# An adaLN transformer block on one core: setup loads reordered, a stack load issued earlier, an extra staging buffer at the start of the FFN

## The chip, the cores and the metric

The kernel runs on one core of one Trainium2 chip. The metric is the time of one execution on the device in microseconds (us); lower is better. The core has five engines with a queue each: TensorE (PE: matmuls, and PEld for its weight loads), VectorE (DVE), ScalarE (ACT), GpSimd (POOL) and SyncE (SP, which here only issues DMAs; ScalarE issues some too). The engines are tied together by semaphores that the kernel sets by hand.

## The reference

```python
mod = (_silu(L0_c) @ L0_wmod).reshape(2, 6, 1, -1)
sa, ca, ga, sb, cb, gb = (mod[:, 0], ..., mod[:, 5])
ga, gb = sign(.) * max(abs(.), 0.25)
h = _layernorm(x) * (1 + ca) + sa                  # x: (2, 1024, 512)
# attention: q, k, v = h @ wq.T, h @ wk.T, h @ wv.T; 16 heads of 32; rope(q), rope(k)
# causal softmax(q k^T / sqrt(32)) v, then @ wo.T
x = x + ga * attention(h)
h = _layernorm(x) * (1 + cb) + sb
x = x + gb * ((silu(h @ w_gate.T) * (h @ w_up.T)) @ w_down.T)      # hidden size 2048
```

All data are float32. Every large product is made of three matmuls on parts: high by high, high by low and low by high, where the high part is a rounded copy and the low part is the rest.

## The kernel before

The 2048 tokens are 16 tiles of 128; tiles 0 to 7 are batch 0. The program has one stream for each engine, and the order in a stream is the order in which the code calls its helpers.

**Setup.** SP loads `c_sb`, x tiles 0 and 1, the rope tables `cos_sb` and `sin_sb`, x tiles 2 and 3, then `wmod_sb` (2 MB, the weights of the first two modulation rows) and three parts of `wqkv_st` (1 MB each). VectorE computes the moments of a tile (`norm1`, `moments`), ScalarE its standard deviation (`std_of`, L909), VectorE normalises it (L1188), and TensorE transposes it (`transpose_xn`, L588). The modulation is made on TensorE (`mod_row_sums`, L569), copied by ScalarE (`take_rows`, L939), turned into columns on TensorE (`mod_columns`, L577) and written by VectorE to `modcol` (L1332). With it ScalarE (`modulate`, L921) modulates tiles 0 and 2, VectorE (`modulate_v`, L1204) tiles 1 and 3. `high_h` and `low_h`/`low_v` make the two parts of a tile, `high_w(w)` (ScalarE, L953) and `low_w(w)` (VectorE) those of the weights. The rope tables are turned on TensorE (`turn_table`, L690) into PSUM, cos ahead of the modulation and sin after it, and copied by ScalarE (`take_table`, L958).

**Projections.** 16 stages follow. Each has two `project_qk` (L604), whose results VectorE ropes; ScalarE makes `roped_hi` (`high_qk`, L935), GpSimd `roped_lo`, and SP stores both to `qk_scr` in DRAM. The buffers of these parts are used in turns of three: `high_qk(k)` waits until the stores of part k - 3 have landed. `project_v` (L620) makes v, and ScalarE copies it (`take_v`, L947).

**Attention.** Heads go in 16 pairs. `load_qk` (L362) loads the stack of a pair from `qk_scr` with three DMAs of 512 KB: pair 0's on SP, all later ones on ScalarE's queue. Pair 1's is issued after the last two `high_qk` and ahead of four `take_v`. TensorE computes scores for the maxima (`score`, L634) and again, transposed, for the exponentials (`score_t`, L657).

**Out projection and second norm.** TensorE makes 16 tiles (`project_out`, L797) into four PSUM banks in turn (`OUT_BANK`), VectorE adds each to `x_res` (`residual`, L1382), and for tiles 0 to 7 the second norm follows at once. The eight PSUM banks are numbered 0 to 7: `bank` is 0 to 3, `wide` is 4 to 7.

**FFN.** There are 16 units: for each batch 8 slices of 256 hidden columns. A unit u has two groups, (u,0) and (u,1), of seven products in the manner of Strassen and Winograd (`group`, L862). Product k of group (u,0) uses bank k, product k of group (u,1) bank (k + 7) mod 8, and waits until that bank is free (`bank_free`). The seven are summed by VectorE in nine operations (`leave_group`, L1461 to L1482), with two silu and a copy (`base_sum`) on ScalarE. The weights of a unit come in `gu_st` (`load_gu`); VectorE makes four sums of them (`sum_w`, L1399 to L1404), ScalarE their high parts (`high_raw`, `high_sums`) and GpSimd their low parts (`low_gu`) in `w_op`. There is one `gu_st`, so the load of unit u waits until GpSimd is through with unit u - 1. `store_w` writes `w_op` of batch 0's units to DRAM for use by batch 1. From unit 1 on the down projection of the unit before follows (`down`, L881).

## Time and profile before

| | |
|---|---|
| median of 3 runs | 1050.09 us (1045.52 to 1050.94) |
| the profiled execution's own time | 1048.39 us |
| its span, first to last instruction | 1046.3 us |
| mean granted TensorE clock | 0.987 |
| TensorE, VectorE busy | 1008.4 us, 710.2 us |
| ScalarE, GpSimd busy | 445.4 us, 433.7 us |

All rows below come from the one profiled execution; its times count from the start of its span. The granted clock is that of TensorE: 1.00 is 2.4 GHz, 0.50 is 1.2 GHz.

### The profile page before, as it was taken

To read this page: it belongs to the slowest core of one execution; us is meant where nothing else is said; L and a number is where in the kernel's file an instruction comes from. 1 tells how busy PE (TensorE), PEld (TensorE's weight loads), DVE (VectorE), ACT (ScalarE), POOL (GpSimd) and SP (SyncE) were. 2 spreads that over 40 slices of the span, in tenths; PEclk is the share of its full clock that TensorE was granted. 3 is DMA by queue.
4 is the path that set the end of the run, shared out by engine and by line. 5 is a ranking of instruction groups with operands and counts; after the bars stand their busy time and mean duration, and the time that the engine had idled before them with its cause. 6 is when DMAs were issued, how large, how long until landed. Compare 5 with 4: busy or idle time off the path is not lost. (4 is left out here: it accounts for less than half of the span.)

```text
span 1046.3 us, 13647 instructions
## 1 busy us (share of the span) xinstructions
PE 1008.4 (96%) x4785; PEld 736.6 (70%) x4785; DVE 710.2 (68%) x1479; ACT 445.4 (43%) x801; POOL 433.7 (41%) x333
## 2 busy tenths in 40 slices
PE   5999999899999999999998899999998999999998
PEld 3788887555555555554776788888886888888887
DVE  4865675566766677770697787878888655666555
ACT  5534422355555555556362454454452222212220
POOL 1335334143332253333255666675566333232341
PEclk8999999799999999999999999999999999999999
DMA  9363646455364565524504553433564443444312
GB/s 359 115 216 100 173 155 178 115 131 129 92 143 98 119 135 115 126 55 117 162 1 181 201 201 148 181 140 136 200 215 178 167 165 141 161 161 160 107 76 80
DMA packets 40483, 152.67 MB, mean 146 GB/s; under 512 B 9040, under 2 KB 9824, under 8 KB 31328
## 3 DMA queue, kind: packets, MB, share of 16 engines
q1 hardware_dynamic: 32432, 94.66, 27.3%
q10 hardware_dynamic: 7984, 57.15, 18.4%
q8 instruction: 38, 0.62, 0.2%
q14 instruction: 29, 0.24, 0.1%
HBM read 96.74 MB, written 50.47 MB: 141 GB/s over the span
## 5 line engine op out<-in xcount | busy, mean ns | idle before, releaser
L1003 ACT ACTIVATE probs<-wide 128x512 f32<-128x512 f32 x288 | 152.8, 601 | 127.0 <-PE wide L657 120.9
L862 PE MATMUL bank<-x_op,w_op 128*128 128x512 f32 x768 | 182.2, 392 | 8.7 <-DVE hidden L1482 5.3
L862 PEld LDWEIGHTS bank<-x_op,w_op 128*128 128x128 f32 x768 | 143.5, 188 | 40.6 <-issue 6.6
L680 PE MATMUL bank<-probs,v_all 128*33 128x512 f32 (+3 forms) x768 | 139.4, 495 | 0.0
L862 PE MATMUL wide<-x_op,w_op 128*128 128x512 f32 x576 | 137.0, 391 | 2.3 <-DVE x_res L1488 1.7
L1674 POOL TENSOR_TENSOR hid_lo<-hidden,hid_hi 128x1024 fp32r<-128x1024 f32 x32 | 79.1, 2475 | 129.2 <-ACT hid_hi L1102 129.2
L862 PEld LDWEIGHTS wide<-x_op,w_op 128*128 128x128 f32 x576 | 108.8, 189 | 25.8 <-issue 3.1
L1589 POOL TENSOR_SCALAR_AFFINE_SELECT probs<-probs 128x512 f32<-128x512 f32 (+1 forms) x80 | 44.2, 553 | 193.8 <-ACT probs L1003 193.8
L657 PE MATMUL wide<-qk 98*128 98x512 f32 (+3 forms) x384 | 116.9, 366 | 1.2 <-ACT probs L1003 1.0
L1281 DVE CUSTOM_DVE_ANT_0 bank<-bank,mask 128x128 f32<-128x128 f32 (+3 forms) x160 | 78.6, 502 | 47.4 <-PE bank L634 45.3
L634 PE MATMUL bank<-qk 96*128 96x128 f32 (+2 forms) x240 | 89.7, 381 | 4.1 <-DMA qk<-qk_scr 2.4
L657 PEld LDWEIGHTS wide<-qk 98*128 98x128 f32 x384 | 71.8, 193 | 20.2 <-ACT probs L1003 10.1
L680 PEld LDWEIGHTS bank<-probs,v_all 128*33 128x33 f32 x768 | 38.7, 111 | 57.6 <-issue 34.7
L1102 ACT ACTIVATE hid_hi<-hidden 128x1024 fp32r<-128x1024 f32 x32 | 33.7, 1056 | 106.5 <-PE bank L881 71.0
L634 PEld LDWEIGHTS bank<-qk 96*128 96x128 f32 x240 | 46.5, 194 | 42.1 <-DVE negmax_b L1281 12.8
L1665 POOL TENSOR_TENSOR dn_st<-dn_st,gates 128x512 f32<-128x512 f32 x32 | 40.8, 1296 | 79.7 <-DMA dn_st<-wffn_dram 79.7
L1558 POOL TENSOR_TENSOR roped_lo<-turn,roped_hi 128x512 fp32r<-128x512 f32 x32 | 41.7, 1320 | 72.9 <-ACT roped_hi L935 72.7
L881 PE MATMUL wide<-w_dn,hid_hi 128*128 128x512 f32 x256 | 68.4, 389 | 0.0
L881 PE MATMUL bank<-w_dn,hid_hi 128*128 128x512 f32 x256 | 68.4, 389 | 0.0
L1284 DVE TENSOR_REDUCE negmax<-bank 128x1 f32<-128x512 f32 x80 | 55.0, 688 | 12.1 <-PE bank L634 12.0
L1281 DVE CUSTOM_DVE_ANT_0 wide<-wide,mask 128x128 f32<-128x128 f32 (+3 forms) x96 | 47.8, 501 | 22.2 <-PE wide L634 21.2
L1488 DVE TENSOR_TENSOR x_res<-bank,x_res 128x512 f32<-128x512 f32 x64 | 43.2, 687 | 26.6 <-PE bank L881 26.6
(169 smaller groups left out, 1809.8 us busy)
## 6 DMA issues: line engine op xcount, KB each, us to landing
w_scr<-w_op ACTq DMA_DIRECT2D x16, 1792.0 KB, 6.6
w_op<-w_scr SPq DMA_DIRECT2D x16, 1792.0 KB, 7.3
qk<-qk_scr ACTq DMA_DIRECT2D x45, 512.0 KB, 7.5
qk_scr<-roped_hi SPq DMA_DIRECT2D x32, 256.0 KB
qk_scr<-roped_lo SPq DMA_DIRECT2D x32, 256.0 KB
gu_st<-wffn_dram SPq DMA_DIRECT2D x8, 1024.0 KB, 5.4
dn_st<-wffn_dram SPq DMA_DIRECT2D x16, 512.0 KB, 5.2
x_t<-x_dram SPq DMA_DIRECT2D x16, 256.0 KB, 6.2
```

What stands on the lines that cost most here:

```text
L634: nc.tensor.matmul(ring_bank(pair, k)[:, 0:width], qk[pair % NV][0:3 * DH, q0:q0 + P], qk[pair % NV][0:3 * DH, c0:c0 + width], start=True, ...
L657: inst = nc.tensor.matmul(exp_bank[n % NW][:, c:c + width], tile[0:3 * DH + 2, k0:k0 + P], tile[0:3 * DH + 2, u * S + q0:u * S + q0 + widt ...
L680: inst = nc.tensor.matmul(bank[half][64 * u:64 * u + DH + 1, q:q + width], v_all[:, v0:v0 + DH + 1], probs[slot % NPB][:, u * TC + c:u * T ...
L862: inst = nc.tensor.matmul(ps_bank(product_bank(m, k)), w_cols(m, wp, w, 1)[:, f * P:(f + 1) * P], x_op[x][:, (2 * xp + f) * TC:(2 * xp + f ...
L881: inst = nc.tensor.matmul(ps_bank(down_bank(k, t)), a[spare(u)][k][:, m * TC + t * P:m * TC + (t + 1) * P], w_dn[spare(u)][part][:, m * D: ...
L1003: nc.scalar.activation(probs[slot % NPB][:, u * TC:(u + 1) * TC], exp_bank[n % NW], ACT.Exp).then_inc(exp_done, 1)
L1281: nc.vector.tensor_tensor_reduce(ps, ps, mask[:, TC - width:TC], -1.0, -MASKED, ALU.add, ALU.min, dst).then_inc(ring_read, 1)
L1284: nc.vector.tensor_reduce(dst, ps, AX.X, ALU.max, negate=True).then_inc(ring_read, 1)
L1488: nc.vector.tensor_tensor(tile, ps_bank(down_bank(k, t)), tile, ALU.add).then_inc(res_done, 1)
L1558: pool.tensor_tensor(roped_lo[k % 3][:, :], turn[k // 2 % 2][k % 2][:, :], roped_hi[k % 3][:, :].bitcast(F32), ALU.subtract).then_inc(qk_l ...
L1589: pool.affine_select(out=blocks, in_=blocks, compare_op=ALU.is_ge, fill=0.0, base=0, pattern=[[0, 2], [0, n], [1, P]], channel_multiplier= ...
L1674: pool.tensor_tensor(hid_lo[spare(u)][k][:, :], hidden[k][:, :], hid_hi[spare(u)][k][:, :].bitcast(F32), ALU.subtract).then_inc(hid_lo_don ...
```

## The change

1. SP loads `wmod_sb` right after x tiles 0 and 1, ahead of the tables and tiles 2 and 3.
2. TensorE's setup order becomes: transposes of tiles 0 and 1, `mod_row_sums(1)`, transposes of tile 2, `mod_columns(1)`, transposes of tile 3, cos table, sin table. The turned cos goes to the two halves of `wide[1]`, the turned sin to banks 0 and 1, which need tiles 0 and 1 modulated first. ScalarE copies each table in two halves, after the first four tiles; its `take_rows(1)` moves between the second and the third std.
3. Tile 2 is modulated by VectorE instead of ScalarE.
4. `load_qk(act, 1)` and its wait for the last projection go ahead of the last two `high_qk`.
5. `OUT_BANK` has six banks instead of four; product k's wait in the first unit follows.
6. Unit 1's weights get a staging buffer of their own, `gu_early`, at 48 KB, loaded once all out projections are done; the load of unit 2 now waits for unit 0's low parts.
7. `store_w(0, 0)` goes from the first `leave_group` to behind `high_sums(0, 1)`, `store_w(0, 1)` from the second one to behind the first.

```diff
-OUT_BANK = (2, 3, 4, 5)
+OUT_BANK = (4, 5, 6, 7, 2, 3)
...
+        gu_early = sb("gu_early", GU, F32, 48 * KB)
...
+        table_halves = ((wide[1][:, 0:TC], wide[1][:, TC:2 * TC]), (bank[0][:, :], bank[1][:, :]))
...
-            return 0 if i in (1, 3) else {0: 1, 2: 2}.get(i, i - 1)
+            return 1 if i == 0 else i - 2
...
+        def gu_of(u):
+            return gu_early if u == 1 else gu_st
+
+        def gu_loaded(eng, u):
+            if u == 1:
+                eng.wait_ge(gu_early_in, 16)
+            else:
+                eng.wait_ge(gu_in, 16 * max(u, 1))
...
             load_x(1)
+            sp.dma_start(wmod_sb[:, :], wmod_a[:, :]).then_inc(wmod_in, 16)
             sp.dma_start(cos_sb[:, :], cos[:, NI * DH:2 * NI * DH]).then_inc(cos_in, 16)
             sp.dma_start(sin_sb[:, :], sin[:, NI * DH:2 * NI * DH]).then_inc(cos_in, 16)
             load_x(2)
             load_x(3)
-            sp.dma_start(wmod_sb[:, :], wmod_a[:, :]).then_inc(wmod_in, 16)
...
                 j = u % NJ
-                after(sp, w_op_lo, 4 * u)
+                if u == 1:
+                    sp.wait_ge(attn_mm, NT)
+                    sp.dma_start(gu_early[:, :], wffn[j * P:(j + 1) * P, 0:GU]).then_inc(gu_early_in, 16)
+                    return
+                after(sp, w_op_lo, 4 if u == 2 else 4 * u)
...
-                if i == 5:
-                    pe.wait_ge(hv_done, 1)
-                elif i >= 4:
-                    pe.wait_ge(h_done, 1 if i == 4 else by_act(i - 2))
+                if i in (4, 5):
+                    pe.wait_ge(table_out, 2)
+                elif i > 5:
+                    pe.wait_ge(h_done, by_act(i - 2))
...
-                    pe.wait_ge((h_done, hv_done)[i], 2)
+                    pe.wait_ge(hv_done, i + 2)
...
-            for i in range(2):
-                transpose_xn(i)
-            pe.wait_ge(table_x, 2)
-            turn_table(cos_x, wide[0])
-            for i in range(2, 4):
-                transpose_xn(i)
+            transpose_xn(0)
+            transpose_xn(1)
             mod_row_sums(1)
+            transpose_xn(2)
             pe.wait_ge(sel_done, 1)
             mod_columns(1)
+            transpose_xn(3)
+            pe.wait_ge(table_x, 2)
             pe.wait_ge(mod_done, 1)
-            turn_table(sin_x, wide[1])
-            pe.wait_ge(table_out, 1)
+            turn_table(cos_x, table_halves[0])
+            pe.wait_ge(h_done, 1)
+            pe.wait_ge(hv_done, 1)
+            turn_table(sin_x, table_halves[1])
...
-                        pe.wait_ge(res_done, NT - len(OUT_BANK) + OUT_BANK.index(t) + 1)
+                        pe.wait_ge(res_done, max(n for n in range(NT) if OUT_BANK[n % len(OUT_BANK)] == t) + 1)
...
             for i in range(4):
                 std_of(i % 2, i + 1)
-            take_table(0)
-            take_rows(1)
+                if i == 1:
+                    take_rows(1)
             high_w(0)
             act.wait_ge(mod_done, 1)
             modulate(0)
             high_h(0)
-            act.wait_ge(hv_done, 1)
-            high_h(1)
-            modulate(2)
-            high_h(2)
-            act.wait_ge(hv_done, 2)
-            high_h(3)
+            for i in range(1, 4):
+                act.wait_ge(hv_done, i)
+                high_h(i)
+            take_table(0)
             take_table(1)
...
+            act.wait_ge(qk_mm, NQK)
+            load_qk(act, 1)
             high_qk(NQK - 2)
             high_qk(NQK - 1)
-            act.wait_ge(qk_mm, NQK)
-            load_qk(act, 1)
             take_v(NT - 4)
             take_v(NT - 3)
...
-                if u < NJ:
+                if 0 < u < NJ:
                     store_w(u, m)
...
             high_raw(0, 1)
             high_sums(0, 1)
+            store_w(0, 0)
             high_x(0, T4)
...
                 if u == 0:
+                    store_w(0, 1)
                     high_raw(1, 0)
...
             modulate_v(1)
+            modulate_v(2)
             modulate_v(3)
```

## Rows read from the trace of the kernel before

**Rows 1.** The page, part 1: busy time, share of the span, instructions

```profile
PE 1008.4 (96%) x4785; PEld 736.6 (70%) x4785; DVE 710.2 (68%) x1479; ACT 445.4 (43%) x801; POOL 433.7 (41%) x333
```

**Rows 2.** Busy time of each engine in a stretch, granted clock, DMA share, GB/s

```profile
40.00:100.00 60.00, 60.00 (x305) 47.98 (x304) 37.67 (x71) 26.35 (x64) 25.32 (x19) 1.00 0.48 158
188.00:200.00 12.00, 11.62 (x37) 7.14 (x35) 8.47 (x27) 4.07 (x8) 3.08 (x3) 0.50 0.75 174
570.00:580.00 10.00, 7.56 (x34) 5.95 (x33) 7.92 (x10) 4.43 (x6) 7.49 (x5) 1.00 0.28 119
589.00:592.00 3.00, 3.00 (x9) 2.35 (x10) 2.19 (x6) 0.56 (x2) 0.00 (x0) 0.61 0.96 410
```

**Rows 3.** DMA issues of the first 60 us: size, us from issue to landing

```profile
wmod_sb<-wmod_a_dram SPq DMA_DIRECT2D x1, 2048.0 KB, 9.2
```

**Rows 4.** Timeline, setup: start, duration, engine, line, operation, [idle before, releaser]

```profile
4.08 0.43 SPq L442 DMA_DIRECT2D wmod_sb<-wmod_a_dram  x1
...
10.88 2.88 PE L690 MATMUL wide<-ident,cos_x 128*32 128x128 f32 x64
...
13.69 1.42 PE L588 MATMUL bank<-ident,xn_first 128*128 128x128 f32 x8
...
15.04 1.92 PE L569 MATMUL wide<-wmod_sb,silu_c 128*32 128x512 f32 x16
...
17.03 1.02 ACT L939 ACTIVATE mod_rows<-wide 128x1024 f32<-128x1024 f32 x1 [2.17 <-PE wide L569]
...
18.20 2.22 PE L577 MATMUL wide<-sel,mod_rows 128*128 128x2 f32 x16 [1.24 <-ACT mod_rows L939]
...
20.76 3.64 PE L690 MATMUL wide<-ident,sin_x 128*32 128x128 f32 x64 [0.33 <-DVE modcol L1332]
...
26.81 1.90 ACT L953 ACTIVATE wqkv_hi<-wqkv_st 128x2048 fp32r<-128x2048 f32 x1
...
29.67 0.29 ACT L909 ACTIVATE std<-mv,eps_sb 128x1 f32<-128x1 f32 x1 [0.96 <-DVE mv L1181]
...
30.27 0.55 DVE L1188 TENSOR_SCALAR xn<-x_t,mv,rstd 128x512 f32<-128x512 f32 x1
```

**Rows 5.** Timeline, end of the projections and first scores

```profile
169.75 0.63 PE L604 MATMUL wide<-h_lo,wqkv_hi 128*128 128x512 f32 x2
...
175.36 0.63 ACT L935 ACTIVATE roped_hi<-turn 128x512 fp32r<-128x512 f32 x1 [0.76 <-DMA qk_scr<-roped_lo]
175.38 2.08 ACTq L362 DMA_DIRECT2D qk<-qk_scr  x3
...
177.57 1.22 ACT L947 ACTIVATE v_all<-bank 128x256 f32<-128x256 f32 x4 [1.58 <-issue]
...
178.37 1.17 PE L620 MATMUL bank<-wqkv_hi,h_hi 128*128 128x512 f32 x4 [2.38 <-ACT v_all L947]
...
187.03 0.45 PE L634 MATMUL bank<-qk 96*128 96x128 f32 x1 [2.42 <-DMA qk<-qk_scr]
```

**Rows 6.** The chain that ended last: a piece from a later unit

```profile
822.85 5.44 PE bank L862 x24
```

**Rows 7.** Timeline, weights of unit 0 and first groups of the FFN

```profile
533.55 2.50 DVE L1404 TENSOR_TENSOR w_sum<-gu_st,w_sum 128x256 f32<-128x256 f32 x1
...
551.23 1.62 PE L862 MATMUL bank<-x_op,w_op 128*128 128x512 f32 x6 [1.33 <-DVE x_res L1382]
...
552.61 1.27 DVE L1382 TENSOR_TENSOR x_res<-wide,x_res 128x512 f32<-128x512 f32 x2
...
564.67 0.43 DVE L1399 TENSOR_TENSOR w_sum<-gu_st 128x256 f32<-128x256 f32 x1 [4.74 <-DMA gu_st<-wffn_dram]
...
572.68 0.68 DVE L1482 TENSOR_TENSOR hidden<-bank,hidden 128x512 f32<-128x512 f32 x1
...
573.51 1.86 PE L862 MATMUL bank<-x_op,w_op 128*128 128x512 f32 x7 [2.44 <-DVE hidden L1482]
...
588.94 2.35 PE L862 MATMUL bank<-x_op,w_op 128*128 128x512 f32 x6 [2.88 <-DVE hidden L1482]
```

More of the change, by code:

```diff
@@ L957, in take_table @@
                 act.wait_ge(table_t, w + 1)
-                nc.scalar.activation((cos_t, sin_t)[w][:, :], wide[w][:, :], ACT.Copy).then_inc(table_out, 1)
+                for h in range(2):
+                    inst = nc.scalar.activation((cos_t, sin_t)[w][:, h * TC:(h + 1) * TC], table_halves[w][h], ACT.Copy)
+                inst.then_inc(table_out, 1)
             for i in range(4):
                 std_of(i % 2, i + 1)
-            take_table(0)
-            take_rows(1)
+                if i == 1:
+                    take_rows(1)
             high_w(0)
@@ L1074, in high_raw @@
             def high_raw(u, m):
-                act.wait_ge(gu_in, 16 * (u + 1))
+                gu_loaded(act, u)
                 after(act, w_op_out[m], 16 * u)
@@ L1080, in high_raw @@
                     act.wait_ge(attn_mm, NI)
-                for first, count, raw in w_pieces(m)[0:2]:
+                for first, count, raw in w_pieces(u, m)[0:2]:
                     inst = nc.scalar.activation(w_cols(m, 0, first, count).rearrange("p (f q) -> p f q", q=P), raw, ACT.Copy)
@@ L1085, in high_sums @@
             def high_sums(u, m):
-                first, count, raw = w_pieces(m)[2]
+                first, count, raw = w_pieces(u, m)[2]
                 act.wait_ge(w_sums, 4 * (2 * u + m + 1))
@@ L1652, in low_gu @@
             def low_gu(u, m):
-                for k, (first, count, raw) in enumerate(w_pieces(m)):
+                for k, (first, count, raw) in enumerate(w_pieces(u, m)):
                     if k != 1:
```

27 lines of the change are left out of this document (14 added, 13 removed).

## The prediction

> **What bounds the kernel now.** I read the page first: TensorE is busy 96% of the span [rows 1]. So a change helps only where TensorE stands idle or runs at a low clock, and the question is where these spots lie. The table of stretches comes next [rows 2]: from 40 to 100 us TensorE is busy 60.00 of 60.00 us, so what precedes 40 us is a run-up, and each us gained there stays gained. Its clock column shows two dips: 0.50 from 188 to 200 us (the lower of the two levels, 1.2 GHz) and 0.61 just after 589. The timeline then gives each idle time before a TensorE row its place and the one who ended it: in attention ScalarE's copy of v and a DMA of the stack [rows 5], at the start of the FFN VectorE's `x_res` and `hidden` [rows 7]. All these spots are touched by this change.
>
> **Part 1, the setup.** On SP's queue the loads of cos, sin and tiles 2 and 3 (128, 128, 256, 256 KB, together 0.79 MB) go behind `wmod_sb`. Before, that load is issued at 4.08 us [rows 4] and lands 9.2 us later [rows 3], at 13.3. At 410 GB/s, the rate of a stretch full of loads [rows 2], 0.79 MB take 1.9 us, so it lands at 11.4. The row sums cost TensorE 1.92 us (13.3), ScalarE's copy 1.02 (14.4, with the hops). Now comes a new wait: TensorE transposes tile 2 ahead of `mod_columns`, and tile 2's std is queued on ScalarE behind that copy. From a std's start to the end of its normalised tile it is 1.15 us (29.67 to 30.82), four transposes cost 0.7 (1.42 for two tiles): 16.1 or a little more. The columns cost 2.22, and `modcol` is out at 18.6, against 20.7 before [rows 4]: 2.1 us earlier. Tile 3's norm runs beside this.
> The rest gives most of it back. VectorE modulates tile 2 as well, a third group of four operations. Both table turns follow `modcol`, 2.88 and 3.64 us on TensorE [rows 4], and end at 25.9 with tile 3's transposes; before, cos was turned in idle time. ScalarE copies until 27.0, then `high_w(1)` takes 1.90 to 29.0, and tile 4's std, queued behind it, gives VectorE its tile at 30.1, where it was 30.8 before. `low_w(1)` and `low_w(2)` follow on VectorE, and TensorE's first v projection waits for them. I take **0.7 us gained**. Bounds: +2.1, if nothing gives it back, and -0.7, if `modcol` comes at 19.5 and both turns cost 3.64 (19.5 + 0.7 + 7.3 + 1.1 + 1.9 + 1.0 = 31.5). `wmod_b` and tiles 6 to 9 are issued earlier on SP's queue, behind the same wqkv loads; nobody waits for them.
>
> **Part 2, the stack of pair 1.** Before, ScalarE issues its three loads at 175.38, beside the last rope part; TensorE comes to the scores at 184.61, waits 2.42 and starts at 187.03 [rows 5]. So the stack takes 11.6 us. After, the issue waits only for the last projection, which ends at 170.38 (169.75 and 0.63). The three issues (2.08 us) are over before the rope parts come, and the stack lands at 182.0. The copy of v that TensorE waits for stood behind these issues, at 177.57; now it can follow the last rope part, at 176.0. TensorE's wait of 2.38 for it falls to 0.9, and TensorE comes to the scores at 183.1, after the stack. Gain **3.9 us** (1.5 and 2.4).
> Then the clock. TensorE idled for 2.38 and 2.42 us within 11 us [rows 5], and the clock was low for the 12 us behind it. In these TensorE was busy 11.62 us at half clock, VectorE 8.47 [rows 2]. At full clock TensorE would need 5.8, so VectorE would set about 8.5: 3.5 us less. After a single idle time of 2.44 us, which ended at 573.51 [rows 7], the stretch from 570 to 580 has 1.00 [rows 2]. After the change one gap of 0.9 is left, so I take the clock as kept, worth **3.0 us**; bounds 0 and 3.5.
> The price of the early issue is contention. The last rope part already waits 0.76 us for a store of `roped_lo` to land before it may write its buffer [rows 5], and 1.5 MB of stack now cross that store. I take no delay; the bound is rival D.
> The Trainium skill, "DMA: Bandwidth & Descriptors", section "Queues, rings and completion order", says that each DMA engine takes turns between the queues that have work, packet by packet. By that rule the store, on SP's queue, keeps a share of each engine whatever ScalarE's queue holds, and the delay is the smaller part of rival D's.
>
> **Part 3, the start of the FFN.** Two edits act. First `OUT_BANK`. A product is 6 matmuls, 1.36 us (5.44 for 24 on the undisturbed path [rows 6]). Product 3 of group (0,0) waits 1.33 us for residual 13, which frees bank 3, to 551.23; product 4 waits for residual 14, out at 553.3 [rows 7]. With six banks, banks 2 and 3 hold tiles 10 and 11, banks 4 to 7 hold 12 to 15. Product 3 starts at 549.9; products 4, 5, 6 and the first of group (0,1), which now want banks 4 to 7, start at 551.3, 552.6, 554.0 and 555.3. Residuals 12 and 13 are out before 551.2, 14 and 15 at 553.3 and 553.9. None waits, the closest by 0.7 us. Product 4 comes 2.1 us earlier.
> Second, `gu_early`. Before, VectorE's sums of unit 1's weights stand in its queue ahead of all of `leave_group(0, 1)` and wait 4.74 us for the load, until 564.67; the last `hidden` of that group is out at 573.36, 8.69 later, and product 2 of group (1,0) waits 2.44 us for it, to 573.51 [rows 7]. After, the load starts when the last out projection ends, before 545.7; even at the 9.2 us of the load of twice its size [rows 3] it is there at 554.9. VectorE goes on at 559.93 and is through at 568.6. TensorE, at 13 products of 1.36 from 549.9, wants product 2 at 567.6 and gets it at 568.8: **4.7 us gained** by both edits. ScalarE's store of group (0,0)'s weights is issued after `high_sums(0, 1)`, so it is out before `high_raw(1, 0)` wants to overwrite them; its two issues lie in ScalarE's idle time. If that cover is gone they delay a silu by well under 1 us. Bounds: 2.1 (banks alone) and 5.9 (TensorE never waits: 573.51 less 567.6).
> The next wait stays. Later TensorE waits 2.88 us for `hidden` of group (1,0), to 588.94 [rows 7]. The chain behind it (sums, `high_sums`, `hid_hi`, `hid_lo`, `base_sum`, nine VectorE operations) starts when VectorE leaves group (0,1), just ahead of TensorE's restart both times. I leave it and the dip after it as they are; without the dip (0.61 over 3 us [rows 2]) 1 to 2 us more would go.
> A slower VectorE speaks against this part: the sum that starts at 533.55 took 2.50 us where one of its size takes 0.43 [rows 7].
> "SBUF — State Buffer" of the Trainium skill, section "Who interferes with whom", gives the rule: a VectorE instruction with two SBUF inputs and a GpSimd one that reads SBUF hold a shared port for a whole instruction each. By that rule the sums, now at 559.9, would meet GpSimd's `low_gu(1, 0)`, lose about 2 us more, and leave 2.7 instead of 4.7.
>
> **The sum.** 0.7 + 3.9 + 3.0 + 4.7 = 12.3 us. The profiled execution took 1048.4 us (span 1046.3), so it would take 1036.1. The median of the runs shown is 1050.1, 1.7 above it; the median after lies between 1036.1 and 1037.8. I say **1037**.
>
> **Rivals.**
> **A, the waits go but the clock does not come back.** The gap before the copy of v stays between 0.9 and 2.4 us. For it: two dips exist, each after gaps. Against: a gap of 2.42 is gone. It gives 9.3 instead of 12.3, so 1039 to 1041.
> **B, the FFN's gain returns at the next wait.** GpSimd, not VectorE, sets the pace of unit 1, and the 2.88 us grow. For it: the slow sum. Against: the chain's start is VectorE's. Of 4.7 the banks' 2.1 stay: 9.7, so 1038.7 to 1040.4; with A 1041.7 to 1043.4.
> **C, the setup does not do what it says**: `modcol` is earlier, but the tables and tile 2 on VectorE give back all of it, or 0.7 more. It moves the sum by 0.7 to 1.4: 1037.5 to 1039.
> **D, slower.** The stack goes ahead of the stores. If 1.5 MB pass first, at 174 GB/s (188 to 200 us [rows 2]), `roped_lo`'s buffer is free x = 9.0 us later, with it ScalarE's last rope part, and behind that in ScalarE's queue the copies of v for which TensorE waits. The gain of 3.9 turns into x - 3.9 lost. The kernel is even at x = 3.9 + 0.7 + 4.7 = 9.3, and at 9.0 the longer gap brings a second stretch at half clock, 3.5 us as the first: -0.3 + 3.5 = 3.2 slower, 1051.6 to 1053.3.
>
> **Chances.** The forecast, within about 2 us: 0.45. A, B or C, or two of them: 0.37, from 1038 to 1044. All of it and the second dip gone too: 0.06 (1031 to 1034). D in part, x of 3 to 8: 0.08 (1042 to 1049). D in full 0.04. The low end is 1029.5: the forecast less the second dip (2), the upper bounds of parts 1 and 3 (1.4 and 1.2), the clock's (0.5) and 2.4 between medians. The high end is 1045, A with B and C. Faster by over 0.5% (5.2 us, about what a measurement of this kernel can tell from no change) is under 1044.8: 0.83; within 0.5%: 0.14; slower: 0.03.
>
> **What would show it.** Right: `modcol` near 18.6 us, the first v projection hardly earlier; the first stack load on ScalarE's queue near 170 us, no wait on a DMA at pair 1's scores and clock 1.00 behind it; no wait on `x_res` in group (0,0); VectorE's sums of unit 1 directly after `leave_group(0, 0)`. Wrong: a last `roped_hi` that waits much over 0.76 us for a store; these sums over 3 us together; a wait in group (1,1) far over 2.9 us; a dip where there was none.

## The result and the profile after

| | before | after |
|---|---|---|
| median of 8 runs each, taken together | 1050.38 us | 1043.02 us (1040.66 to 1044.46) |
| ratio, 95% interval | | 0.994, 0.9917 to 0.9962 |
| profiled execution's own time | 1048.39 us | 1041.79 us |
| its span, granted clock | 1046.3 us, 0.987 | 1040.1 us, 0.992 |

The change is faster by 0.6%: 7.4 us between the medians, 6.6 between the profiled executions, where 12.3 were forecast. On two other chips it gave 0.1 and 3.4 us (below).

The engines' busy time, on the page of the kernel after; it answers to [rows 1].

```profile
span 1040.1 us, 13653 instructions
## 1 busy us (share of the span) xinstructions
PE 1004.5 (97%) x4785; PEld 734.7 (71%) x4785; DVE 709.8 (68%) x1483; ACT 443.4 (43%) x799; POOL 432.5 (42%) x333
```

TensorE has the same work; the 6.2 us of span came out of its idle time and its clock. The timeline shows where. First the setup, kernel after, against [rows 4] (L586 is the row sums, L594 the columns, L708 a table turn, L605 a transpose):

```profile
10.77 3.25 PE L586 MATMUL wide<-wmod_sb,silu_c 128*32 128x512 f32 x16
16.22 0.66 PE L605 MATMUL bank<-ident,xn_first 128*128 128x128 f32 x4 [2.19 <-DVE xn_first L1209]
16.71 3.21 PE L594 MATMUL wide<-sel,mod_rows 128*128 128x2 f32 x16
20.81 3.36 PE L708 MATMUL wide<-ident,cos_x 128*32 128x128 f32 x64
24.00 1.92 PE L708 MATMUL bank<-ident,sin_x 128*32 128x128 f32 x64
38.76 1.17 PE L621 MATMUL wide<-h_hi,wqkv_hi 128*128 128x512 f32 x4 [0.34 <-DVE turn L1257]
```

The row sums start 4.3 us earlier and take 3.25 us instead of 1.92, the columns 3.21 instead of 2.22. The columns end at 19.92, so `modcol` comes near 20.2, not at 18.6. The second projection stage starts at 38.76; before, at 38.68. The first v projection still comes a little earlier (34.97 against 35.32 us), but the second stage waits 0.34 us for VectorE's rope, and nothing is left of it.

Attention, kernel after, the same timeline; it answers to [rows 5]. L674 is `score_t`, L651 `score`, L637 `project_v`, L697 the first product with v.

```profile
171.14 3.15 ACTq L366 DMA_DIRECT2D qk<-qk_scr  x3
...
175.42 1.24 SPq L491 DMA_DIRECT2D qk<-m_rows  x2
...
176.41 0.63 ACT L954 ACTIVATE roped_hi<-turn 128x512 fp32r<-128x512 f32 x1 [1.14 <-DMA qk_scr<-roped_lo]
176.95 1.19 ACT L966 ACTIVATE v_all<-bank 128x256 f32<-128x256 f32 x4
...
177.73 1.17 PE L637 MATMUL bank<-wqkv_hi,h_hi 128*128 128x512 f32 x4 [1.00 <-ACT v_all L966]
...
185.50 1.22 PE L674 MATMUL wide<-qk 98*128 98x512 f32 x2 [4.76 <-DMA qk<-m_rows]
186.52 1.91 PE L637 MATMUL bank<-wqkv_hi,h_hi 128*128 128x512 f32 x4
...
191.35 0.23 PE L651 MATMUL bank<-qk 96*128 96x128 f32 x1
...
198.67 1.92 PE L697 MATMUL bank<-probs,v_all 128*33 128x512 f32 x12
```

The wait for v fell from 2.38 to 1.00 us and the one for the stack is gone. In their place stands one of 4.76 us that was not there before: `score_t` waits for a copy that `place_max(0)` makes, `m_rows` to two rows of pair 0's `qk`, 8 KB per DMA. Behind it four matmuls of v take 1.91 us instead of about 1.08. Pair 1's first scores start at 191.35, 4.3 us later than before. The stack, issued from 171.14 to 174.29, was not in at 182.0 as forecast either: its last load landed 11.0 us after its issue at 173.7, near 184.7. The table of stretches, kernel after, against [rows 2]:

```profile
184.00:190.00 6.00, 4.50 (x11) 3.54 (x12) 0.00 (x0) 1.64 (x4) 0.42 (x1) 0.51 0.43 168
190.00:192.00 2.00, 2.00 (x10) 1.73 (x9) 0.39 (x3) 0.00 (x0) 0.00 (x0) 0.75 0.35 106
188.00:200.00 12.00, 11.21 (x47) 7.43 (x47) 8.30 (x29) 3.71 (x8) 3.08 (x3) 0.87 0.63 154
```

The low clock moved forward, from 188 to 200 us to 184 to 191, where TensorE makes v; the scores now run at 1.00. That wins back nearly what the new wait costs. The copy itself, by the tile view of `m_rows`, before and after:

```profile
DMA to landing us min/median/max: 2.3/2.7/3.1
```

```profile
DMA to landing us min/median/max: 6.0/7.7/9.4
```

The FFN, kernel after, against [rows 7] (L881 is `group`, L1421 to L1426 the sums of unit 1's weights):

```profile
545.03 5.60 PE L881 MATMUL bank<-x_op,w_op 128*128 128x512 f32 x24
550.47 5.60 PE L881 MATMUL wide<-x_op,w_op 128*128 128x512 f32 x24
...
559.24 0.67 DVE L1421 TENSOR_TENSOR w_sum<-gu_early 128x256 f32<-128x256 f32 x1
559.83 0.41 DVE L1422 TENSOR_TENSOR w_sum<-gu_early 128x256 f32<-128x256 f32 x1
...
567.36 2.97 PE L881 MATMUL bank<-x_op,w_op 128*128 128x512 f32 x12 [0.41 <-DVE hidden L1504]
...
567.78 2.39 POOL L1696 TENSOR_TENSOR hid_lo<-hidden,hid_hi 128x1024 fp32r<-128x1024 f32 x1 [1.91 <-ACT hid_hi L1121]
567.91 2.55 DVE L1424 TENSOR_TENSOR w_sum<-w_sum,gu_early 128x256 f32<-128x256 f32 x1
...
582.76 2.29 PE L881 MATMUL bank<-x_op,w_op 128*128 128x512 f32 x6 [2.87 <-DVE hidden L1504]
```

The waits of 1.33 and 4.74 us are gone and that of 2.44 is 0.41. Product 2 of group (1,0) starts 22.33 us after the first product of the FFN instead of 27.85 (573.51 less 545.66): 5.5 us. The wait of 2.88 is 2.87.

So of the 6.2 us of span 5.6 lie in the FFN, whose start comes only 0.6 us earlier than before (545.66 and 545.03). From the end of the last q/k projection (170.38 before, 171.10 after) to the score row behind the first product with v (200.64 and 200.52) it is 30.3 us before and 29.4 after: 0.9 gained, and 0.7 of it is lost by the later end of that projection. Other profiles of equal work differ by more than this 0.9 in the same stretch (see below), so it is a reading of two executions and not a measured gain.

### The profile page after: what moved, and what is told of

The parts are those of the page before. It is cut to its first block and busy times, and to the rows that moved or that the text cites. A ratio compares the mean times of both kernels' runs of the same rounds, so it can differ in the third digit from the quotient of the medians.

```text
span 1040.1 us, 13653 instructions
## 1 busy us (share of the span) xinstructions
PE 1004.5 (97%) x4785; PEld 734.7 (71%) x4785; DVE 709.8 (68%) x1483; ACT 443.4 (43%) x799; POOL 432.5 (42%) x333
## 5 line engine op out<-in xcount | busy, mean ns | idle before, releaser
L881 PE MATMUL bank<-x_op,w_op 128*128 128x512 f32 x768 | 181.7, 391 | 4.5 <-DVE hidden L1504 3.3
L881 PEld LDWEIGHTS bank<-x_op,w_op 128*128 128x128 f32 x768 | 143.7, 188 | 35.7 <-DVE hidden L1504 3.3
L881 PE MATMUL wide<-x_op,w_op 128*128 128x512 f32 x576 | 136.9, 391 | 1.7 <-DVE x_res L1510 1.7
L697 PE MATMUL bank<-probs,v_all 128*33 128x512 f32 (+3 forms) x768 | 137.7, 490 | 0.0
L881 PEld LDWEIGHTS wide<-x_op,w_op 128*128 128x128 f32 x576 | 108.9, 189 | 24.9 <-issue 2.1
L674 PE MATMUL wide<-qk 98*128 98x512 f32 (+3 forms) x384 | 115.8, 363 | 5.9 <-DMA qk<-m_rows 4.8
L651 PE MATMUL bank<-qk 96*128 96x128 f32 (+2 forms) x240 | 87.7, 373 | 2.0 <-DVE negmax_b L1302 1.4
L674 PEld LDWEIGHTS wide<-qk 98*128 98x128 f32 x384 | 70.6, 190 | 24.6 <-ACT probs L1022 10.1
L697 PEld LDWEIGHTS bank<-probs,v_all 128*33 128x33 f32 x768 | 38.3, 110 | 56.7 <-issue 33.9
L651 PEld LDWEIGHTS bank<-qk 96*128 96x128 f32 x240 | 45.2, 188 | 38.9 <-DVE negmax_b L1302 13.3
```

The costliest lines, as they stand in the source:

```text
L651: nc.tensor.matmul(ring_bank(pair, k)[:, 0:width], qk[pair % NV][0:3 * DH, q0:q0 + P], qk[pair % NV][0:3 * DH, c0:c0 + width], start=True, ...
L674: inst = nc.tensor.matmul(exp_bank[n % NW][:, c:c + width], tile[0:3 * DH + 2, k0:k0 + P], tile[0:3 * DH + 2, u * S + q0:u * S + q0 + widt ...
L697: inst = nc.tensor.matmul(bank[half][64 * u:64 * u + DH + 1, q:q + width], v_all[:, v0:v0 + DH + 1], probs[slot % NPB][:, u * TC + c:u * T ...
L881: inst = nc.tensor.matmul(ps_bank(product_bank(m, k)), w_cols(m, wp, w, 1)[:, f * P:(f + 1) * P], x_op[x][:, (2 * xp + f) * TC:(2 * xp + f ...
```

## The experiments

"Time" is the median; each ratio is against the kernel before on the same chip, with its interval (it is not exactly the quotient of the two medians and differs from it by up to 0.0018). One profile of each kernel was read, and the low-clock stretches do not lie at the same places in all of them, so that places are compared by differences within one profile.

| | time, us | ratio (95%) |
|---|---|---|
| chip 1, before | 1046.52 | |
| FFN edits only | 1040.71 | 0.9951 (0.9936 to 0.9966) |
| stack late | 1042.96 | 0.9969 (0.9949 to 0.9990) |
| old setup | 1041.30 | 0.9953 (0.9938 to 0.9968) |
| v first | 1040.26 | 0.9944 (0.9931 to 0.9958) |
| chip 2, before | 1046.83 | |
| `gu_early` only | 1044.21 | 0.9983 (0.9962 to 1.0003) |
| one third early | 1043.61 | 0.9987 (0.9967 to 1.0007) |
| stack on SP | 1044.35 | 0.9982 (0.9959 to 1.0005) |
| warm start | 1041.16 | 0.9940 (0.9922 to 0.9958) |
| chip 3, before | 1047.27 | |
| own room | 1042.05 | 0.9953 (0.9934 to 0.9971) |
| v first, old setup | 1042.36 | 0.9965 (0.9942 to 0.9989) |
| after, again | 1047.19 | 1.0007 (0.9986 to 1.0028) |
| 4 KB packets | 1041.17 | 0.9947 (0.9926 to 0.9968) |
| chip 4, before | 1047.85 | |
| FFN edits only, again | 1042.56 | 0.9949 (0.9926 to 0.9972) |
| after, a third time | 1044.46 | 0.9968 (0.9947 to 0.9989) |
| 4 KB packets, old setup | 1039.45 | 0.9925 (0.9897 to 0.9953) |
| 4 KB packets, FFN edits, stack late | 1042.82 | 0.9943 (0.9921 to 0.9964) |

**The FFN edits alone.** The kernel before with edits 5 to 7 of the change.

```diff
-OUT_BANK = (2, 3, 4, 5)
+OUT_BANK = (4, 5, 6, 7, 2, 3)
...
+        gu_early = sb("gu_early", GU, F32, 48 * KB)
```

> The kernel before with the FFN edits alone (six banks, gu_early, the two stores of w_op). Theory 1 (nearly all of the gain is the FFN's; the setup gives nothing and the early stack takes back what it gives): 5.5 us less than before, so within 1 us of the changed kernel; product 2 of group (1,0) starts 5 to 6 us after where its group's start would put it before, and the wait of 2.9 us in group (1,1) is there. Rival (the setup and the stack do give 1 to 3 us that the profile hides): 3 to 4.5 us less than before.

It is 5.8 us under the kernel before, and product 2 of group (1,0) comes 22.33 us after the FFN's first, as with the whole change. This alone carries the measured gain; the rival, 3 to 4.5 us, did not come.

**The stack late again**, all else as after.

```diff
-            act.wait_ge(qk_mm, NQK)
-            load_qk(act, 1)
             high_qk(NQK - 2)
             high_qk(NQK - 1)
+            act.wait_ge(qk_mm, NQK)
+            load_qk(act, 1)
```

> The changed kernel with the stack of pair 1 issued after the last rope parts again. Theory 1 (the stack, issued early, delays the 8 KB DMA of m_rows that score_t(0) waits for): that DMA lands within 4 us again, TensorE's wait of 4.76 us for it is gone, the wait of about 2.4 us on the stack at pair 1's first scores and the half clock behind it are back; total within 1 us of the changed kernel. Rival (m_rows is late because of the stores on SP's own queue, whatever ScalarE's queue holds): the wait for m_rows stays above 2 us and the kernel is 2 us or more slower than the changed one.

In the profiled execution the last `high_qk` found its buffer free, so the stack went out at 175.41, 0.17 us ahead of `m_rows` (175.58), which then landed 7.5 us after its issue, with a wait of 2.77. In the kernel before, with the stack issued 0.6 us behind the first of them, it was 3.1. So the expectation (landing within 4 us, no wait) was missed. In the two profiles of the FFN edits alone, with the stack late too, the copy landed 3.1 us after its issue with the stack 0.9 us behind its first DMA (176.09 and 175.16), and 5.7 us with both at once (174.66 and 174.64). The late place does not by itself protect the small copy; a fraction of a us decides.

**The old setup**, all else as after: SP's order, TensorE's order, ScalarE's and VectorE's shares of before.

```diff
             load_x(1)
-            sp.dma_start(wmod_sb[:, :], wmod_a[:, :]).then_inc(wmod_in, 16)
...
             load_x(3)
+            sp.dma_start(wmod_sb[:, :], wmod_a[:, :]).then_inc(wmod_in, 16)
```

> The changed kernel with the setup of before (loads, order, tile 2 on ScalarE). Theory 1 (the setup is worth nothing): within 0.5 us of the changed kernel, the second projection stage starts at 38.7 us in both. Rival (the 0.3 us by which the first v projection came earlier is real and is carried on): 0.3 to 1 us slower.

The second stage starts at 38.55, 0.2 us earlier than with the new setup. Over all profiles: with the old setup it starts at 38.20 to 39.19 (median 38.66 of 8), with the new one at 38.76 to 41.26 (39.39 of 9, the warm start left out). The table of stretches shows the clock at 0.50 for the columns (18 to 20 us) in the kernel after and at 0.92 before. The new setup costs some 0.7 us. The stack is early here, and `m_rows` landed 9.2 us after its issue, but TensorE waited only 1.35 us for it, as v had come 2.67 us late: ScalarE's last rope part waited 2.81 us for a store to land, so in this execution the store was delayed as well. Three times of chip 1 stand side by side: 1040.71 with the FFN edits alone, 1041.30 with the early stack added (this kernel), 1042.96 with the new setup added instead (the stack late). Neither addition gained anything, though the intervals overlap. The row sums, two profiles of the kernel after on other chips (again, and a third time):

```profile
11.85 3.35 PE L586 MATMUL wide<-wmod_sb,silu_c 128*32 128x512 f32 x16 [0.69 <-DMA wmod_sb<-wmod_a_dram]
```

```profile
11.78 3.47 PE L586 MATMUL wide<-wmod_sb,silu_c 128*32 128x512 f32 x16 [0.82 <-DMA wmod_sb<-wmod_a_dram]
```

They wait for the load itself, so each us by which it lands late is lost; in the old order it had landed before TensorE came. And they take 3.21 to 3.64 us in every profile of the new order but the warm start, and 1.92 us in every one of the old, where the cos turn stands ahead of them.

**v first.** TensorE makes the last v and pair 1's first three scores ahead of `score_t(0, 0)` and `score_t(0, 1)`.

```diff
-            for u in range(2):
-                score_t(0, u)
             project_v(NT - 1)
             pe.wait_ge(v_out, NT - TPC)
             for item in max_items(-3):
                 score(*item)
+            for u in range(2):
+                score_t(0, u)
```

> The changed kernel with one change of order on TensorE: the last v projection and pair 1's first three scores go ahead of pair 0's first transposed scores, which wait for m_rows. Theory 1 (the wait for m_rows and the cold clock after it are what the early stack costs): TensorE waits at most 2.5 us for m_rows instead of 4.76, the clock stays at 1.00 from 185 to 190, and the kernel is 3 to 5 us faster than the changed one. Rival (the stack itself lands no earlier than 185 us, so that pair 1's scores wait instead): the same wait under another name, within 1 us of the changed kernel.

`m_rows` still lands 8.8 us after its issue, but now TensorE works meanwhile: waits of 0.76, 1.09 and 0.31 us. The low clock comes later, on the scores: it is 0.50 from 190 to 198 us. The 1.09 us are for the stack itself, for which no wait had been forecast. So the wait can be covered by order; the clock was not kept by it.

**`gu_early` without the banks**: the FFN edits with the old `OUT_BANK`.

```diff
-OUT_BANK = (4, 5, 6, 7, 2, 3)
+OUT_BANK = (2, 3, 4, 5)
```

> The kernel before with gu_early and the two moved stores, but four banks in OUT_BANK. Theory (the two FFN edits add up: 2.1 us for the banks, the rest for gu_early): in the FFN's first group the waits of 1.3 and 0.6 us for x_res are back, VectorE is as early as in the changed kernel, and so product 2 of group (1,0) starts no later than there, measured from the group's start: the banks' 2.1 us are hidden behind VectorE. Then the time is within 0.5 us of the kernel with both. Rival (they add up): 2 us slower than the kernel with both.

From the FFN's first product to the one that waits 2.9 us it is 43.28 us before (588.94 less 545.66), 37.73 with both edits (582.35 less 544.62) and 39.29 with `gu_early` alone (585.39 less 546.10). So `gu_early` gives 4.0 us and the banks another 1.6 on top of it, of 5.6. I had expected the banks' part to be hidden behind VectorE; the rival, that the two add up, is nearer. The banks alone were not run.

**One third of the stack early**, two thirds behind the last rope part.

```diff
-            load_qk(act, 1)
+            load_qk(act, 1, (0,))
             high_qk(NQK - 2)
             high_qk(NQK - 1)
+            load_qk(act, 1, (1, 2))
```

> The changed kernel with one of the stack's three loads (512 KB) early and two after the last rope parts. Theory 1 (m_rows lands late when the stack is issued ahead of it, whatever it is that passes first): the first third is through before m_rows is issued at 175.4 us, the other two are issued behind it: m_rows lands in under 4.5 us, no wait of TensorE for it, and the stack arrives 2 to 3 us earlier than with all three late. 2 to 4 us faster than the changed kernel. Rival (m_rows waits for the stores of rope parts on its own queue): it lands after 7 us or more as in the changed kernel, and no gain.

`m_rows` was issued at 175.80, after one third (171.52) and before two (176.53), and landed 8.4 us later; wait 3.65. I had expected it to be nearly undisturbed. In that execution ScalarE's queue moved 38 packets from 176 to 178 us, most likely still those of the first third, as its loads start to move some 2 us after their issue. So the copy met both parts, as in the rival's case.

**The stack on SP**, behind `m_rows` on the same queue.

```diff
-            load_qk(act, 1)
...
             place_max(0)
+            sp.wait_ge(qk_mm, NQK)
+            load_qk(sp, 1)
```

> The changed kernel with pair 1's stack issued on SP's queue right behind m_rows, ahead of the last four stores. Theory 1 (order of issue decides): m_rows lands in under 4 us, the stack has the engines to itself and lands within 9 us, at about 185, TensorE waits under 2 us for it, ScalarE's copies of v start 2 us earlier than with the three issues ahead of them: 3 to 5 us faster than the changed kernel. Rival (issues on one queue still interleave and m_rows waits): a wait of 3 us or more for m_rows.

There `m_rows` is issued at 175.53 and the stack behind it on the same queue, from 176.81. The DMA view from 176 to 178 us in this profile (KB each, median us to landing):

```profile
qk<-m_rows SPq DMA_DIRECT2D x2, 8.0 KB, 2.0
```

The two DMAs land 1.9 and 2.2 us after their issue, sooner than in the kernel before, and TensorE does not wait for them: for the copy the expectation held, the order of issue decides. The stack came 4.01 us late for pair 1's scores, where under 2 were expected, and so a wait of another name took its place.

Another stretch of low clock (0.58 and 0.74 from 385 to 395 us) follows an idle time of TensorE, 2.97 us up to 384.94, for which the profile names no releaser. Three other profiles have both at this place (v first with the old setup, the FFN edits again, the kernel after a third time: 3.18, 3.21 and 3.08 us idle, then 0.66, 0.66 and 0.70 from 385 to 390); the other fourteen have neither. The kernel after and the FFN edits alone each have it in one profile and not in another, so it belongs to the execution and not to an edit. What TensorE stood for there is not shown.

**Warm start.** 20 idle matmuls ahead of and between the first transposes.

```diff
+            warm(18)
             transpose_xn(0)
+            warm(2)
             transpose_xn(1)
```

> The changed kernel with 20 matmuls of no use on TensorE (18 ahead of the first transposes, 2 between them), which only keep it busy. Theory 2 (the setup gave nothing because the row sums and the columns now run at half clock, 1061 ns a matmul instead of 592): the row sums take 1.9 us instead of 3.25, modcol is out by 1.5 to 2.5 us earlier than 20.2, the second projection stage starts 0.5 to 1.5 us earlier. Rival (the chain behind modcol, on VectorE and ScalarE, takes it all): modcol is earlier, but the second stage starts within 0.3 us of the changed kernel's.

In the profiled execution `wmod_sb` landed only at 13.4 us and the second stage started at 41.71, so it says nothing on what a warm TensorE would give: the row sums took 2.91 us, and the granted clock fell to 0.78 from 12 to 16 us, while TensorE waited for the load. The time was 5.7 us under the kernel before. Whether that is the warm-up stays open, as no profile shows it: neither the expectation nor its rival was tested.

**Room of its own for pair 1's stack**, loaded by SP one third at a time in stages 13 to 15.

```diff
+        qk_first = sb("qk_first", 4 * S, F32R, 32 * KB)
...
+                if st >= 13:
+                    sp.wait_ge(lo_done, low_by_pool(NT - 1))
+                    load_qk(sp, 1, (st - 13,))
```

> The kernel after, but pair 1's stack has 16 KB per partition of its own (where x tiles, xn and h stood) and its three loads go out on SP one at a time in projection stages 13, 14 and 15, so that nothing of it is in flight when the last rope parts, the small copy of the maxima (m_rows) and the copies of v come. Theory (the three waits at the start of attention come from the stack crossing the stores and the small copy): m_rows lands within 3.8 us as in the kernel before, the waits of 4.76 us and for the stack are gone, only the wait of 1 to 2.4 us for v is left, and pair 1's first scores start at 184 to 185. If the granted clock follows the idle gaps it stays at 1.00 after them, the first slot behind pair 0's scores ends near 194 instead of 200.5, and the time is 1035 to 1037. Rival 1, the dip comes at this place whatever the gaps are: the clock falls anyway somewhere from 176 to 200, the slot ends near 197, time 1038.5 to 1040. Rival 2, the contention is only moved: stages 13 to 15 lose 3 us or more to ScalarE's waits for stores, time 1041 or more.

Both waits on a DMA are gone, and rival 2 came in their place. The copy itself was late even so: it landed 8.3 us after its issue and not within 3.8, as the last third of the stack had been issued 0.7 us ahead of it (174.91) on the same queue. TensorE did not wait for it because v came later still. ScalarE's last rope parts, kernel with the room:

```profile
172.27 0.63 ACT L963 ACTIVATE roped_hi<-turn 128x512 fp32r<-128x512 f32 x1 [2.89 <-DMA qk_scr<-roped_lo]
175.00 0.63 ACT L963 ACTIVATE roped_hi<-turn 128x512 fp32r<-128x512 f32 x1 [2.10 <-DMA qk_scr<-roped_lo]
179.54 0.63 ACT L963 ACTIVATE roped_hi<-turn 128x512 fp32r<-128x512 f32 x1 [3.91 <-DMA qk_scr<-roped_lo]
```

On SP's queue the loads hold up the stores, and v comes 3.36 us late. This is rival D's mechanism at its clearest. It acts from ScalarE's queue too, in part: with the stack early there, the last rope part's wait for a store was 1.14 us in the kernel after (0.76 before), but 0.62 to 2.81 over the seven such profiles with packets of 8 KB.

**v first with the old setup**, and **the kernel after, again**, on the same chip.

> The kernel after with the setup of before and with TensorE's order at the end of the projections changed: the last v and pair 1's first scores go ahead of pair 0's transposed scores. Theory (the setup edits give nothing, the order takes most of the 4.76 us wait for m_rows): the two differences seen one at a time, 1.7 and 2.8 us of 1043.0, are mostly one and the same gain in the same place, so 1039.5 to 1041, 2 to 3 us under the kernel after on the same chip. If they add: 1038 to 1039. Rival (both were scatter of the clock's dips from run to run): within 1 us of the kernel after on the same chip.

> The kernel after once more, on the same chip as the two others. Theory: 7 to 8 us under the kernel before, small copy of m_rows landing at 8 us or more after its issue, a wait of 4 to 5 us for it at pair 0's transposed scores, half clock behind it. Rival: the wait was of one execution only; then the landing is under 5 us here.

`m_rows` landed up to 9.2 us after its issue and TensorE waited 5.07 us: the new wait is no chance of one execution. The gain is less certain: here it is 0.1 us, where 7 to 8 were expected. The FFN's part stands in this profile as in the first (product 2 of group (1,0) 22.32 us after the first product); where the rest went is not shown. v first with the old setup is 4.8 us faster than it, more than the 2 to 3 expected.

**Packets of 4 KB.** Six loads of 256 KB instead of three of 512 KB, each row of a load 4 KB long; a second kernel has the old setup too.

```diff
+                if pair == 1:
+                    for u in range(2):
+                        eng.dma_start(dst.rearrange("p w (u t) -> p w u t", u=2)[:, :, u, :],
+                                      qk_scr[b, gg, :, parts, h + u, :]).then_inc(qk_in[pair % NV], 16)
+                    continue
```

> The kernel after, but pair 1's stack is loaded in packets of 4 KB instead of 8 KB: six DMAs of 256 KB instead of three of 512 KB, same bytes, same place in ScalarE's queue. The small copy of m_rows is 32 packets of 512 bytes. Theory (packets of the two queues take turns on a DMA engine, and each small packet waits for one large one, 0.43 us of an engine for 8 KB): with packets half as long the extra landing time of m_rows halves, from 9.4 us to 6 to 7, and the wait at the transposed scores from 4.8 to 1.5 to 2.5. Rival (what counts is the volume that was put in ahead of it): landing 9 us or more, the wait as before. In both the six issues take ScalarE about 4 us, which may delay its last rope part by up to 1 us.

> The whole change less its setup edits, with pair 1's stack in six loads with packets of 4 KB. Theory (packets of the stack and of the small copy take turns): m_rows lands 5.5 to 7.6 us after its issue, TensorE waits under 1 us for it, and the time is 3 to 6 us under the whole change on this chip, as e12_packets was. Rival (e12_packets was only a chip's scatter): within 2 us of the whole change.

They are 6.0 and 5.0 us faster than the kernel after on their chips, and the second is the fastest measured: 0.9925 of the kernel before. The DMA view from 176 to 182 us, first the kernel after, then 4 KB packets with the old setup (q10 is ScalarE's queue, q1 SP's; packets, MB, share of 16 engines):

```profile
q10 hardware_dynamic: 164, 1.08, 67.7%
q1 hardware_dynamic: 159, 0.25, 17.0%
```

```profile
q10 hardware_dynamic: 337, 1.09, 68.1%
q1 hardware_dynamic: 229, 0.33, 16.5%
```

The same bytes, but in the trace's records of single packets (172 to 186 us) one of 8 KB held an engine for 0.50 us and one of 4 KB for 0.24, and SP's queue passes 229 packets instead of 159. What TensorE then finds, kernel with 4 KB packets and the old setup (here L679 is `score_t`, L656 `score`, L702 the product with v):

```profile
178.14 1.15 PE L642 MATMUL bank<-wqkv_hi,h_hi 128*128 128x512 f32 x4 [1.68 <-ACT v_all L969]
...
182.88 0.73 PE L679 MATMUL wide<-qk 98*128 98x512 f32 x2 [1.77 <-DMA qk<-m_rows]
...
186.17 0.22 PE L656 MATMUL bank<-qk 96*128 96x128 f32 x1
...
193.49 1.92 PE L702 MATMUL bank<-probs,v_all 128*33 128x512 f32 x12
```

And its stretches:

```profile
175.00:200.00 25.00, 20.72 (x95) 13.08 (x93) 12.57 (x44) 10.94 (x23) 7.82 (x7) 1.00 0.69 185
```

`m_rows` lands at most 6.9 us after its issue (7.6 with the new setup) instead of 9.2 to 9.7, and the stack's last load after 7.9 (8.8) instead of 11.0 to 11.8. TensorE waits 1.77 us at `score_t`, more than the "under 1 us" expected, and the clock stays at 1.00 from 175 to 200 us. With the new setup it waited 0.29 us there, but 2.10 for v, whose copies stood behind the six issues (5.74 us). From the last projection to the row behind the first product with v it is 24.5 us (25.1 with the new setup), against 29.4 in two profiles of the kernel after and 27.3 in the third.

**FFN edits only and the whole change, on one chip.**

> The kernel before with the FFN edits alone, once more, now on one chip with the whole change. Theory (the early stack turns one wait into another and the setup edits give nothing, so both together are worth 0 to minus 2 us): 5 to 6 us under the kernel before, and 0 to 3 us under the whole change. Rival (the two parts are worth the 1 to 2 us that the first timing of the whole change left beside the FFN's 5.5): the whole change is 1 us or more faster than this kernel.

> The whole change, once more. Theory: m_rows lands 9 us after its issue, TensorE waits 4 to 5 us for it, and the time is 3 to 7 us under the kernel before, so that the pooled gain over the chips is nearer 5 than 7 us. Rival: the result of e11_after (no gain) is repeated.

The whole change is 1.9 us slower than its FFN part, 3.4 us under the kernel before. The intervals of the two ratios overlap (by 0.0025), so this alone would not show it; the first timings of both on different chips, 0.994 and 0.9951, lean the other way, and 1.0007 leans further to a loss. Nowhere is there room for the 7.6 us that setup and stack were forecast to give. In the third profile of the whole change `m_rows` landed 9.7 us after its issue, as expected, but TensorE waited only 2.09 us for it, since v had already come 2.81 late. There the store was delayed with the stack on ScalarE's queue:

```profile
179.50 0.63 ACT L954 ACTIVATE roped_hi<-turn 128x512 fp32r<-128x512 f32 x1 [2.25 <-DMA qk_scr<-roped_lo]
```

**4 KB packets with the stack late.**

> The FFN edits alone, with pair 1's stack issued late as before, but in six loads with packets of 4 KB. ScalarE's four copies of v stand behind six issues instead of three. Theory: the small copy is not in anybody's way here, so smaller packets give it nothing; the copy of v for which TensorE waits comes 1 to 3 us later, and the time is 0 to 2 us above the same kernel with 8 KB packets. Rival (smaller packets make the stack itself land sooner, whatever stands beside it): the last load lands 2 us or more earlier and the time is 1 to 3 us under it.

The time is 0.3 us above that with 8 KB packets. The last load landed 7.7 us after its issue instead of 9.4, and the copy of v waited for by TensorE came 3.25 us late instead of 1.60, behind six issues: one pays for the other. Here small packets do not pay, as they cross nothing that TensorE waits for. On the same chip the early place with small packets is 3.4 us faster than the late place with them (1039.45 against 1042.82), and 3.1 faster than the late place with large ones (1042.56); the intervals overlap.

The stretch from the last q/k projection to the row behind the first product with v, over the profiles: 26.6, 26.9, 27.4, 28.1 and 30.3 us with the stack late in packets of 8 KB; 26.7, 27.3, 29.4, 29.4 and 30.6 with it early and TensorE's order as after; 27.9 late, 24.5 and 25.1 early with 4 KB. So in these profiles the early place gained nothing with large packets, and with small ones it did.

## Why the prediction was right and where it failed

**The forecast of 1037 us failed; 1043.02 lies in the range.** Three terms of the sum were wrong, and one was right.

**Part 2, the stack: the step that failed.** It said that the price of the early issue is contention, looked at one DMA only (the store of `roped_lo`), and took no delay. In the first profile the store was hardly delayed, the wait for it grew from 0.76 to 1.14 us; in two others with the early stack it was 2.25 and 2.81, and v came 2.81 and 2.67 us late. So "no delay" held by luck there. And SP's queue carries another DMA in the same us, `m_rows`, for which `score_t(0, 0)` waits. Before, its second DMA landed 3.1 us after its issue, some 3 us ahead of TensorE, which was busy with v until 181. After, it is issued at about 176.1 (half of the 1.24 us behind 175.42), lands 9.4 us later and sets TensorE's restart at 185.50. The 3.9 us of waits that went came back as 4.76 us of one wait. The trace before shows no wait on it, so no view of waits could name it; the list of DMAs by line does.

The DMA views of SP's queue show how the copy is held up, the kernel before from 174 to 176 us and the kernel after from 178 to 180 (packets, MB, share of 16 engines):

```profile
q1 hardware_dynamic: 195, 0.38, 51.7%
```

```profile
q1 hardware_dynamic: 58, 0.08, 18.7%
```

With the stack in flight the queue moves 0.08 MB in 2 us where it moved 0.38. The copy's 32 packets of 512 bytes took only 0.04 us each, and the 16 of its first DMA went out within 0.7 us of each other (179.65 to 180.34), but the first left 4.2 us after the issue, against 1.3 before. What stands ahead of them on SP's queue are the 2 KB packets of the stores. So the copy is late because the stores ahead of it share the engines with the stack. That early stack and late copy go together is shown by the runs; that it is the order behind the stores and not the engines' load alone is argued from these records, and the run with the stack behind the copy (2.2 us) agrees. The rule of the Trainium skill that the prediction weighed ("DMA: Bandwidth & Descriptors", "Queues, rings and completion order": engines take turns between queues, packet by packet) fits: the stores kept a share, but a small one, as each of their packets gives way to one four times its size. The runs with 4 KB packets agree with it.

Behind this slip stands a second one: the stack took 13.6 us from its first issue (171.14 to 184.7) and not 11.6. With TensorE at the scores at 183.1, as forecast, a wait for it would have been left; with v first it was 1.09 us.

**The clock, 3.0 us.** Its condition (one gap of 0.9 us left) did not come about: behind 4.76 us idle the clock was at half from 184 to 191. Where two gaps of 1.68 and 1.77 us are all that is left, with 4 KB packets and the old setup, the clock stays at 1.00, and the stage is 4.9 us shorter than after. Rival A (waits gone, clock low) was the wrong way round: the wait stayed and the scores had their clock. But with v first, no gap over 1.1 us was left and the clock still fell on the scores, so the step from one gap of 0.9 us to a kept clock is not borne out even where its condition nearly held. The size of a gap alone does not settle it, and what does stays open.

**Part 1, the setup, 0.7 us: rival C.** The step "the row sums cost TensorE 1.92 us" took a duration from a place where TensorE had just turned cos for 2.88 us. With that turn gone they took 3.25 to 3.47 in the three profiles of the kernel after, and the columns 3.01 to 3.21. In the first profile luck made this good: the two table turns took 5.1 us (20.81 to 25.92) where 6.5 were put down, and so ended when forecast, at 25.9. And the new order moved the chain's start onto the landing of a load, which differs from run to run: in the other two profiles the row sums waited for it until 11.8, and the second stage started at 39.8. Over all profiles the new setup costs about 0.7 us, rival C's far bound.

**Part 3, the FFN, 4.7 us: right, at 5.5.** Order of edits, waits that go and the wait that stays all came as told. Two terms were off. Product 4 of group (0,0) came 2.3 us earlier (5.44 us after the FFN's first product instead of 7.78), where 2.1 were forecast, but on top of `gu_early` the banks gave 1.6 at the end of the chain. VectorE's nine operations and the sums took 7.97 us from 559.24 to 567.21, not the 8.69 read before. The feared slowing did not come, as GpSimd stood idle from 559.62 to 563.46, when VectorE summed. It came 8 us later: the sum of 128x256 at 567.91 took 2.55 us beside GpSimd's `hid_lo` (2.39 us) and ended 0.3 us behind it, and in the kernel before the one at 533.55 [rows 7] stood beside a GpSimd row of 2.57 us. The wait of 2.87 us comes at the end of the chain behind it; how much of it this sum costs was not tested. "SBUF — State Buffer" of the Trainium skill, "Who interferes with whom", says that such a pair takes a shared port in turn, an instruction at a time; these rows agree.

**The sum.** Of 12.3 us 5.5 came from part 3, 0.9 from part 2 less the 0.7 later end of the projections, and nothing from part 1, as far as two profiles can tell. Rival D (slower) did not happen as put: the wait for the store reached 2.81 us and not 9, though part of its mechanism was there.

## What to carry to other kernels

Before a large transfer is moved, list every DMA that will be in flight beside it and every one that TensorE needs soon, also those on which nobody waits now; and look at what stands ahead of a small one on its own queue. For a small one, cut the large one's packets or give TensorE other work until it lands; to issue the large one behind it protects the small one (2.2 us here), but costs the large one its lead (4.01 us of wait). Take the duration of a step from a row whose engine was as busy just before as it will be. And ahead of a load that is merely early, ask what hid its late landings.

## What was not expected of the hardware

- A copy of two times 8 KB took 9.4 us instead of 3.1 with a load of 1.5 MB on another queue, and 2.2 when it stood ahead of that load on the same queue. With half the packet size of the large load it was 6.9 to 7.6.
- The granted clock's column shows 1.00 for the start of the setup while the same row sums take 3.25 or 1.92 us: there the matmul's own duration tells more than the column.
- In four of eighteen profiles TensorE stands idle for 3.0 to 3.2 us near 384 us with no releaser in the profile, and a granted clock of 0.58 to 0.70 follows; the others, of equal work there, have neither. The runs of one kernel spread over 4 to 11 us, and single profiles could not settle 1 to 2 us here.
